# Window attention's products, sums and softmax division placed anew over the four turns of a group

## What was changed

The score products of GpSimd are spread as five in turn 0 and three in turn 1 (two ahead of its bias additions and one behind) in place of six and two. VectorE's sums move: the score sum 3 and the value sum 4 go behind `choose`, other sums go to other head outputs, and the value sum 1 goes ahead of the residual. The softmax division is split into three calls: the sum with its reciprocal at the head of turn 2, and the product with the reciprocal after head output 0. The normalisation of windows 0 to 3 of the next group but one goes from the head of turn 0 to the end of turn 3, for groups after the first.

```diff
--- before.py
+++ after.py
@@ -526,12 +526,14 @@
                     if not first:
                         norm3(j - 1)
                     if more and b == 1:
-                        scores_of(6, 7)
+                        scores_of(5, 6)
                     if more and b == 3:
                         values_of(6, 7)
                     bias_x1(j, b)
                     if not last:
                         add_projection_bias(j + 1, b + 1, (g * 2 + (b + 1) // 2 + 1) * 32)
+                    if more and b == 1:
+                        scores_of(7)
                     if more and b == 0:
                         if g == 0:
                             rstd1_of(n)
@@ -546,7 +548,7 @@
                     if not last:
                         norm2(j + 1)
                     if more and b == 0:
-                        scores_of(2, 3, 4, 5)
+                        scores_of(2, 3, 4)
                     if more and b == 1:
                         settle(g, b)
                     if more and b == 2:
@@ -823,10 +825,12 @@
                 then(dve, nc.vector.tensor_tensor(probs[:], probs[:],
                                                   red[:].unsqueeze(1).to_broadcast([P, WS, WS * H]), ALU.subtract), shifted, n + 1)
 
-            def window_divide(n):
+            def window_total(n):
                 dve.wait_ge(exped, n + 1)
                 s.done(nc.vector.tensor_reduce(red[:], by_key, axis=X, op=ALU.add))
                 s.done(nc.vector.reciprocal(red[:], red[:]))
+
+            def window_divide(n):
                 then(dve, nc.vector.tensor_tensor(probs[:], probs[:], red[:].unsqueeze(1).to_broadcast([P, WS, WS * H]),
                                                   ALU.mult), probs_ready, n + 1)
 
@@ -879,6 +883,7 @@
                 sum_scores(0, i)
             window_scale(0)
             window_shift(0)
+            window_total(0)
             window_divide(0)
             for i in range(WS):
                 if i not in POOL_FIRST:
@@ -960,28 +965,27 @@
                     j = g * GB + b
                     first = g == 0 and b == 0
                     last = not more and b == GB - 1
-                    if more and b == 0:
-                        if g == 0:
-                            norm1_stats(n)
+                    if more and b == 0 and g == 0:
+                        norm1_stats(n)
                         norm1(n)
+                    if more and b == 0 and g > 0:
+                        norm1(n, range(2, 4))
                     if more and b == 1:
                         sum_scores(n, 4)
-                        sum_scores(n, 5)
                     if more and b == 2:
-                        window_divide(n)
-                    if more and b == 3:
-                        sum_values(n, 4)
-                        sum_values(n, 5)
+                        window_total(n)
                     for u in range(CH):
                         head_outputs(u, j, b, last)
                         if more and b == 0 and u >= 1:
                             for part in QKV_PARTS[u]:
                                 window_qkv(n, *part)
-                        if more and b == 1 and u == 3:
-                            sum_scores(n, 6)
-                        if more and b == 2 and u in (3, 5):
-                            sum_values(n, u // 2 - 1)
-                        if more and b == 3 and u in (2, 4):
+                        if more and b == 1 and u in (2, 5):
+                            sum_scores(n, 5 + u // 5)
+                        if more and b == 2 and u == 0:
+                            window_divide(n)
+                        if more and b == 2 and u == 5:
+                            sum_values(n, 0)
+                        if more and b == 3 and u in (1, 3, 5):
                             sum_values(n, 5 + u // 2)
                     if not last:
                         start_sequence(j, b)
@@ -989,6 +993,8 @@
                         sum_scores(n, 0)
                     if more and b == 1:
                         sum_scores(n, 7)
+                    if more and b == 2:
+                        sum_values(n, 1)
                     residual2(0, g, j, b, last)
                     if first:
 
@@ -1013,11 +1019,15 @@
                             sum_values(n, 3)
                         maxima(1, j, b)
                         maxima(2, j, b)
-                        if more and b == 0:
-                            sum_scores(n, 3)
                         maxima(3, j, b)
                     if not first:
                         choose(j - 1)
+                    if more and b == 0:
+                        sum_scores(n, 3)
+                    if more and b == 2:
+                        sum_values(n, 4)
+                    if more and b == 3 and g + 2 < NG:
+                        norm1(n + 1, range(2))
                     residual2(1, g, j, b, last)
                     if first:
                         ps, value = full("RANK", j, b)
```

## The computation

```python
x = x + window_attention(layernorm(x))        # softmax(q k^T / 4 + bias) v over 8 tokens, then a projection
x = x + cross_attention(layernorm(x), ctx)    # softmax(q k^T / 8) v over 77 tokens, then a projection
h = layernorm(x)
e = argmax(h @ router_w + router_b)           # one expert for each token
a, g = split(h @ w1[e] + b1[e])
x = x + (a * sigmoid(g)) @ w2[e] + b2[e]
```

## Baseline

| | before |
|---|---|
| median of 3 runs | 1285.41 us (1283.1 to 1286.23) |
| profiled execution: time, span | 1288.73 us, 1287.0 us |
| busy over the span | PE 90%, PEld 76%, DVE 66%, ACT 47%, POOL 51% |
| turns 0, 1, 2, 3 of a group, between the third norms | 66.6, 36.7, about 38.5, 40.5 us |
| PE busy in 340.0 to 406.5 us (a turn 0) | 58.34 of 66.5 us |
| PE busy in 406.5 to 443.0 us (a turn 1) | 35.96 of 36.5 us |

### Its profile

One profiled execution on the slowest core, in us unless ns is written; L12 is line 12 of the kernel. 1 busy time (PEld: TensorE's weight loads), 2 busy tenths in 40 slices (PEclk: granted clock), 3 DMA queues, 4 the chain that ended last, 5 costly groups with the idle time before them and its releaser, 6 DMA issues. The chain is left out here.

```text
span 1287.0 us, 22229 instructions
## 1 busy us (share of the span) xinstructions
PE 1157.4 (90%) x8064; PEld 978.8 (76%) x8064; DVE 850.8 (66%) x1501; ACT 603.3 (47%) x1003; POOL 654.4 (51%) x542
## 2 busy tenths in 40 slices
PE   4999689988898998998899999817999999999996
PEld 2666457877676777676777888607999999999996
DVE  3688346767548766568774444336888888888883
ACT  1243322544414535423454445315667666666662
POOL 6347208575539474476583222341466555555551
PEclk9999899999999999998999999958999999999998
DMA  8433301111120111301114111034577666666650
GB/s 178 132 119 114 96 19 43 45 29 45 32 64 11 43 27 38 52 11 30 44 34 133 40 44 37 18 124 164 173 254 238 214 230 227 222 197 221 222 180 2
DMA packets 95383, 133.47 MB, mean 104 GB/s; under 512 B 42394, under 2 KB 76908, under 8 KB 89411
## 3 DMA queue, kind: packets, MB, share of 16 engines
q1 hardware_dynamic: 79299, 111.30, 27.9%
q0 software_dynamic: 16000, 21.07, 6.1%
HBM read 113.04 MB, written 24.73 MB: 107 GB/s over the span
## 5 line engine op out<-in xcount | busy, mean ns | idle before, releaser
L1782 PE MATMUL psH<-xhigh,whigh 128*128 128x256 f32 x736 | 209.8, 285 | 8.1 <-DVE wlow L1630 6.7
L1782 PE MATMUL psH<-xlow,whigh 128*128 128x256 f32 x736 | 207.4, 282 | 0.0
L1782 PE MATMUL psH<-xhigh,wlow 128*128 128x256 f32 x736 | 207.4, 282 | 0.0
L1630 DVE TENSOR_TENSOR wlow<-staged,whigh 128x2048 fp32r<-128x2048 f32 x69 | 157.8, 2288 | 0.0
L1285 PEld LDWEIGHTS psD<-vo,pT 128*128 128x128 f32 x1024 | 124.6, 192 | 32.9 <-issue 20.1
L1782 PEld LDWEIGHTS psH<-xhigh,whigh 128*128 128x128 f32 x736 | 141.6, 192 | 9.0 <-issue 6.9
L1285 PE MATMUL psD<-vo,pT 128*128 128x128 f32 x1024 | 135.9, 279 | 13.6 <-DVE o L902 4.9
L1699 ACT ACTIVATE whigh<-staged 128x2048 fp32r<-128x2048 f32 x69 | 132.3, 1919 | 28.6 <-PEq L137 17.1
L1782 PEld LDWEIGHTS psH<-xlow,whigh 128*128 128x128 f32 x736 | 140.6, 191 | 0.0
L1782 PEld LDWEIGHTS psH<-xhigh,wlow 128*128 128x128 f32 x736 | 140.5, 191 | 0.0
L1524 POOL TENSOR_TENSOR idle<-e_less 128x1 f32<-128x1 f32 x42 | 49.6, 1180 | 172.4 <-DVE ys L1657 91.1
(11 more groups left out here) (218 smaller groups left out, 2690.0 us busy)
## 6 DMA issues: line engine op xcount, KB each, us to landing
staged<-in_L_ffn_w SPq DMA_DIRECT2D x69, 1024.0 KB, 5.0
tokens<-out_rows POOLq DMA_DIRECT2D x32, 256.0 KB
kT<-k_cols SPq DMA_DIRECT2D x16, 308.0 KB, 2.9
vo<-v_rows SPq DMA_DIRECT2D x16, 308.0 KB
xb<-in_x SPq DMA_DIRECT2D x32, 128.0 KB
b2s<-in_L_ffn_b SPq DMA_DIRECT2D x23, 128.0 KB
k_cols<-qT SPq DMA_DIRECT2D x4, 616.0 KB
v_rows<-pT SPq DMA_DIRECT2D x4, 616.0 KB
```

The lines of the kernel that those rows point to most:

```text
L1630: tt(wlow[par][:, i, :], staged[:, i, :], whigh[par][:, i, :].bitcast(F32), ALU.subtract)\
L1782: ins = mm(psH[:, q % 2 * PAIR + c, part, :], lhs, rhs, start=i == 0, stop=i == len(passes) - 1)
```

## Timing with the edit

The edit saved 1.7% of the run time.

| | before | after |
|---|---|---|
| median of 5 runs each, taken in turn | 1286.23 us (1283.1 to 1287.86) | 1264.16 us (1262.11 to 1265.22) |
| ratio | | 0.9833, 95% interval 0.9817 to 0.9848 |
| profiled execution: span | 1287.0 us | 1262.3 us |
| busy: PE, DVE, POOL | 90%, 66%, 51% | 91%, 67%, 52% |

A forecast was written before the change was run, and what follows sets the result against it. TensorE was taken to set the time, VectorE mattering only where TensorE waits for it. Terms: 8 + 3 + 2.5 - 3 = 10.5 us less, so 1275 us, range 1265 to 1285.5 us.

The forecast's parts named there:

- the heads of turns 2 and 3: Split division and thinner start of turn 3 return half of TensorE's head-output waits, about 2.5 us.
- The choice of the expert at the end of turn 0: A GpSimd product holds `cand`; moving it and the sum frees one-hot and maxima waits in two groups, about 8 us.
- The head of turn 0: Normalising half the windows a turn earlier returns about 1.5 us of the 2.6 us wait, twice: 3 us.
- The cost in turn 1: GpSimd's added product makes the second norm and exponent about 1 us late: about 3 us lost over three groups.
- The way to the other side: Turn 1's product and sums, delayed, hold norm, shift and maxima 5 us per group: some 1290 us; slower given 0.10.

## Looking back

### Why the prediction was wrong

The direction and the places were right; the time, 1264.16 us, fell 0.8 us below the range of 1265 to 1285.5 us, since the forecast gain of 10.5 us was half of the measured 21.5 us. (A group is four sequences, a turn the work on one of them, the trunk the first 700 us, which the groups fill.)

The main cause of the gain is that TensorE's waits for VectorE in the window-attention weave were taken out at three places of comparable weight. Alone on the kernel before, the new placing of the value sums with the split division (the value part) took 9.7 us off, that of the score products and sums (the score part) 8.2 us and the early normalisation 5.7 us.

**The step that failed: the heads of turns 2 and 3.** The prediction gave "half of the head-output waits, about 2.5 us" to the split division and the thinner start of turn 3. Alone, the value part measured 9.7 us. In the trunk it is 8.1 us: 0.8 us in each of three turns 2 and 2.1 to 2.5 us in each turn 3, less 1.1 us that turns 0 and 1 lost. With the sums at the head of turn 3 put back into the changed kernel 6.0 us returned and turn 3 went from 38.4 to 40.5 us. The term was sized from one line of TensorE's waits only, head-output matmuls waiting for VectorE's outputs (4.4 us). By turns, that line has 1.3 us in each turn 2, 0.2 us in each turn 1 and nothing in turn 3. What turn 3 waited for stood under other names; before, 240 to 690 us, and turn 3 of group 0 alone:

```profile
PE psA L1295 <- DVE o L902: 4.8, 6, 1.5
...
PE psD L1285 <- ACT xT L627: 4.1, 3, 1.4
```

```profile
PE psA L1295 <- DVE o L902: 1.5, 2, 1.1
PE psD L1285 <- ACT xT L627: 1.4, 1, 1.4
```

The copy xT on ScalarE was no cause: after the change the same matmuls start 0.9 us before it. They waited for VectorE's head output 0, which stood behind two sums of 2.29 us each. The transposes of the head outputs (the first line) waited for VectorE as well; their wait in turn 3 of group 0 fell from 1.5 to 0.7 us. No run takes the split of the division apart from the moved sums of turn 2, or the two sums ahead of head output 0 from those placed at later head outputs.

**What the prediction left out: the clock.** It counted waits alone. Behind the waits of 2.6 us the matmuls ran for some microseconds at a granted clock of 0.50 (1.2 GHz), the same four products in 1.07 us and not 0.60. With the waits gone, turns 0 and 1 of groups 1 and 2 ran at 1.00, and about 4.6 of the 12.1 us saved there are matmuls that became shorter. Two kernels with one part each show that the waits did it. With the early normalisation alone, turn 0 of group 1 rose from 0.97 to 1.00, while turn 1, behind the wait for the choice of the expert, was at 0.96. With the score part alone it was turn 1 that rose, from 0.95 to 1.00, while turn 0 stayed at 0.97.

The other steps:

- **The choice of the expert at the end of turn 0: right, in mechanism and size.** The prediction read `cand`, a step of that choice on 128 x 16 values that takes 0.17 us elsewhere and 2.87 us here, as held by a GpSimd product, and put 8 us on freeing it and the maxima (of the attention scores, just ahead of it) in two groups. With the score part alone on the kernel before, turn 0 became 4.7 and 4.6 us shorter in groups 1 and 2. With GpSimd's sixth product put back into the changed kernel, and the sums left where they are, turn 0 lost 4.4 and 3.9 us again, with a 0.17 us operation held for 4.15 us until the product ended. With the sum alone put back, the choice was not held; turn 0 became 1.8 us longer, turn 1 1.35 us shorter. So the product did it, and the place of the sum little on balance. The Trainium skill, page "SBUF — State Buffer", section "Who interferes with whom", states that a VectorE instruction with two SBUF inputs contends with a GpSimd instruction that reads SBUF, and that `tensor_reduce` on trn2 never does. The traces agree: `cand` and `onehot` end within 0.04 us of a product's end, while a reduction takes 2.29 us beside the products (at 397.83 before) and 2.29 us with GpSimd idle (at 391.79 after).
- **The head of turn 0: mis-sized.** The prediction counted the half normalisation's own 1.5 us, twice; alone on the kernel before it gave 4.1 and 1.9 us. It took away TensorE's whole wait for the window transposes, 2.6 and 1.6 us, because the first of them no longer depend on what stands at the head of turn 0: the token placement of the previous turn, in group 1 with a 2.77 us wait for a scatter, and then the normalisation. The rest is the clock: behind the 2.6 us wait of group 1 it fell to 0.50 and TensorE's busy time in that turn was 1.5 us longer; behind the 1.6 us of group 2 it stayed at 1.00. Why the scatter was late in that group and not in the next is not settled.
- **The cost in turn 1: about the right size, by luck.** The prediction charged 3 us because GpSimd's extra product would make the second norm late. It did not: that norm waited for VectorE, with GpSimd idle for 0.62 us before it, as the 5.67 us of idle before the change had room for a product of 4.5 us. Turn 1 became 1.8 and 1.1 us longer for two other reasons that partly cancel: waits of 0.83, 0.22 and 1.54 us in group 1 for head outputs that now lie behind VectorE's sums, against 0.9 and 1.2 us that the matmuls of groups 1 and 2 gained at the higher clock.
- **The way to the other side did not come**: no group lost 5 us in turn 1, the largest loss was 1.8 us.

### What to carry to other kernels

Size the gain of moving an operation by every wait of the pacing engine behind it, under whatever name: sum the gaps in that engine's timeline from the moved work on, and check in the program what a wait's instruction really needs, since the releaser named is only the one that ended last. Look at the granted clock behind each long wait too: here a wait of 2.6 us cost up to 1.5 us more in the matmuls that followed. A tiny VectorE operation on two SBUF inputs that takes microseconds may be held rather than working: compare its end with GpSimd's, move the GpSimd operation that reads SBUF, and fill the place beside it with reductions. Moves that free different places nearly added up here: the three parts alone gave 23.6 us, together 21.5 us.

### What the runs showed of the hardware beyond that

The normalisation, with one SBUF tensor and two per-partition scalars, is held too. In the changed kernel four of these operations took 1.51 us at the end of turn 3 and 3.37 us at the head of turn 0; VectorE's and GpSimd's timelines:

```profile
333.17 1.51 DVE L789 TENSOR_SCALAR xw<-xw,mv,rs 128x256 f32<-128x256 f32 x4
...
337.16 3.37 DVE L789 TENSOR_SCALAR xw<-xw,mv,rs 128x256 f32<-128x256 f32 x4
```

```profile
337.70 1.32 POOL L467 TENSOR_TENSOR x<-x,bo_b 128x512 f32<-128x512 f32 x1
339.10 1.28 POOL L446 TENSOR_TENSOR xb<-xb,bproj_b 128x512 f32<-128x512 f32 x1
```

The slow four end at 340.53, just behind GpSimd's two bias additions (340.38). The kernel before shows the same eight operations with and without: in group 1, when GpSimd's additions ended at 344.07, and in group 2, beside additions from 524.22 to 526.88.

```profile
344.13 3.05 DVE L787 TENSOR_SCALAR xw<-xw,mv,rs 128x256 f32<-128x256 f32 x8
...
523.67 4.90 DVE L787 TENSOR_SCALAR xw<-xw,mv,rs 128x256 f32<-128x256 f32 x8
```

The two go together in these traces; no run moved the additions alone.
